# A macaron block of two mixture-of-experts layers around linear attention: a new order in the expert loops

**Profiler page.** How to read it: one execution, slowest core, us unless ns; L and a number is a source line. 1 busy time by engine, 2 the same in 40 slices (tenths; PEclk the granted TensorE clock), 3 DMA queues, 4 the chain that set the end, 5 groups by cost and what they waited for, 6 DMA issues and landing times.

```text
span 764.9 us, 15328 instructions
## 1 busy us (share of the span) xinstructions
PE 706.8 (92%) x5773; PEld 539.6 (71%) x5773; DVE 506.8 (66%) x1146; ACT 377.8 (49%) x593; POOL 305.7 (40%) x264
## 2 busy tenths in 40 slices
PE   6849999999999997999999999967999999999995
PEld 3327877777877884777878777744778778778874
DVE  7565667667667654569777876656676666676762
ACT  2436356366366333565555556321653663663660
POOL 5144457457467522010011100035064665674642
PEclk9969999999999999999999999997999999999998
DMA  9819833423421106221022101113214224322000
GB/s 303 251 30 403 277 91 104 141 89 96 141 90 40 35 21 245 65 84 57 28 85 82 55 28 56 57 55 121 75 64 135 85 84 138 96 90 89 8 2 0
DMA packets 52127, 76.45 MB, mean 100 GB/s; under 512 B 6174, under 2 KB 44388, under 8 KB 51752
## 3 DMA queue, kind: packets, MB, share of 16 engines
q1 hardware_dynamic: 44392, 62.25, 24.8%
q0 software_dynamic: 7680, 13.46, 5.6%
HBM read 60.16 MB, written 27.33 MB: 114 GB/s over the span
## 4 chain that ended last, share of the span: by engine, by line
PE 62%; DVE 9%; issue 8%; POOL 7%; DMA 6%; ACT 5%; POOLq 0%; SPq 0%; DVEq 0%; ACTq 0%
PE ps L861 18%; PE ps L1040 14%; PE ps L1028 13%; PE ps L1045 7%; DMA xe<-tok,slot_id 4%; POOL xe L601 4%; PE ps L1009 2%; PE ps L1114 2%; POOL w_hi L610 2%; PE ps L889 2%; DVE w_lo L1502 2%; PE ps L880 1%; ACT r_xn_both L770 1%; DMA b_sb<-in_L_ffn_b_dram 1%; ACT arena L770 1%
## 5 line engine op out<-in xcount | busy, mean ns | idle before, releaser
L1516 DVE TENSOR_TENSOR arena<-r_xn_both,arena 128x640 f16<-128x640 f32 x128 | 115.9, 907 | 84.9 <-ACT r_xn_both L770 78.6
L770 ACT ACTIVATE arena<-ps,b_cols 128x640 f16<-128x640 f32 x128 | 101.6, 794 | 113.5 <-PE ps L1028 76.6
L601 POOL DMA_INDIRECT xe<-tok,slot_id x80 | 101.0, 1263 | 53.1 <-issue 53.1
L1028 PE MATMUL ps<-xT_lo,w_hi 128*128 128x320 f16 x512 | 112.4, 301 | 0.0
L1028 PE MATMUL ps<-xT_hi,w_hi 128*128 128x320 f16 x512 | 112.3, 301 | 0.0
L1028 PE MATMUL ps<-xT_hi,w_lo 128*128 128x320 f16 x512 | 112.0, 301 | 0.0
L770 ACT ACTIVATE r_xn_both<-ps,b_cols 128x640 f32<-128x640 f32 x128 | 100.8, 787 | 0.0
L1040 PE MATMUL ps<-w_hi,arena 128*128 128x256 f16 x640 | 84.9, 273 | 8.0 <-DVE w_lo L1502 8.0
L610 POOL TENSOR_SCALAR w_hi<-w_sb 128x1024 f16<-128x1024 f32 x32 | 89.1, 2813 | 0.3
L1040 PE MATMUL ps<-w_lo,arena 128*128 128x256 f16 x640 | 84.7, 273 | 0.0
L1045 PE MATMUL ps<-w_hi,arena 128*128 128x256 f16 x640 | 80.3, 273 | 0.0
(11 more groups left out here) (221 smaller groups left out, 1274.4 us busy)
## 6 DMA issues: line engine op xcount, KB each, us to landing
w_sb<-in_L_ffn_w_dram SPq DMA_DIRECT2D x32, 1024.0 KB, 5.9
tok<-rows_first SPq DMA_DIRECT2D x2, 2064.0 KB, 10.4
tok<-rows SPq DMA_DIRECT2D x8, 516.0 KB, 3.3
rows_first<-in_L_attn_x_dram SPq DMA_DIRECT2D x8, 512.0 KB, 7.5
out_dram<-rows SPq DMA_DIRECT2D x8, 512.0 KB, 3.0
x<-x_rows SPq DMA_DIRECT2D x7, 512.0 KB, 3.8
b_sb<-in_L_ffn_b_dram SPq DMA_DIRECT2D x2, 1024.0 KB
xe<-tok,slot_id POOLq DMA_INDIRECT x80, 3.2
```

The costliest lines, as they stand in the source:

```text
L601: pool.indirect_dma_start(xe[n % 2][:, s, :], None, tok[ph], bass.IndirectOffsetOnAxis(ap=slot_id[:, e * NS + s:e * NS + s + 1], axis=0), ...
L770: nc.scalar.activation(dst.rearrange("p (a t) -> p a t", a=2), ps[:, b:b + 2, 0:HALF], ACT.Relu, scale=H_SCALE / W_SCALE, bias=b1_cols[:, ...
L1028: mm = nc.tensor.matmul(ps[:, b + a, 0:HALF], w_part[:, k, m * P:(m + 1) * P], x_part[:, k, a * HALF:(a + 1) * HALF], start=(k == 0 and i ...
L1516: nc.vector.tensor_tensor(hT_lo[:, m, :], h_full[:, m % 2, :], hT_hi[:, m, :], ALU.subtract).then_inc(s_hlo, 1)
```

**Old kernel.**

| what | value |
|---|---|
| time, median of 3 runs (range) | 765.39 us (764.72 to 767.72) |
| time of the profiled execution, its span | 766.6 us, 764.9 us |
| TensorE (PE) busy | 706.8 us, 92% of the span |
| DVE, ScalarE (ACT), GpSimd (POOL) busy | 506.8, 377.8, 305.7 us |
| chain that ended last: PE, DVE, issue, POOL, DMA, ACT | 62%, 9%, 8%, 7%, 6%, 5% |
| gathers of slot tiles (line 601), 80 of them | 101.0 us on POOL, mean 1263 ns |
| mean granted TensorE clock | 0.974 of full speed |

**Task.**

```python
def _ffn(x, wg, w1, b1, w2, b2):
    tokens = x.reshape(-1, 256)
    gates = softmax(tokens @ wg)
    expert = argmax(gates)                      # top 1
    pos = position of the token in its expert's queue
    keep = pos < 640
    dispatched = gather of the kept tokens by expert and pos      # 8 x 640 x 256
    h = relu(einsum('ecm,emf->ecf', dispatched, w1) + b1)
    y = einsum('ecf,efm->ecm', h, w2) + b2
    return (gate * y) put back at each kept token's row, 0 elsewhere

x = x + 0.5 * _ffn(layernorm(x), ...)
x = x + linear_attention(layernorm(x), ...)     # 16 heads of 16, feature map exp(R x - |x|^2 / 2)
x = x + 0.5 * _ffn(layernorm(x), ...)
```

**Modification.**

- `w1_high` and `w1_low` of an expert layer's first expert are made during the routing: in the first layer between `first_copy` and `first_choose`, in the second in the tail of attention.
- In the first layer's routing DVE makes three of four lane one-hots of each half and ScalarE one, instead of two each; `first_counts(1)` stands ahead of the slot table.
- DVE makes the gates' one-hots after the first expert's slots are normalized and split, and TensorE multiplies them (`gate_table`) after the first expert's `hidden`, into another bank.
- Eighteen warming products ahead of the first slots' transposes become twelve ahead and six behind.
- `expert_out` multiplies w2_hi for two slot tiles first, and then w2_lo and h's low half; the next expert's transposes are split over two slot tiles; DVE's order among `slot_add`, `slots_norm`, `w1_low` and `slots_T_low` changes.
- Warming products in attention read the projections' weights instead of w1_hi.

The diff, cut to its core:

```diff
             def first_lane(g):
-                for i in (2, 3):
-                    ...
+                for j in range(NJ):
+                    ins = nc.scalar.activation(lane_away[:, g, j, :], lane[:, :], ACT.Abs, scale=-1.0,
+                                               bias=f_row(g, 4)[:, HB - 1, j:j + 1])
...
             for n in range(HB + 1, NBAT):
                 first_copy(n)
+                if n > HB + 1:
+                    w1_high(0, 0, 0, n - HB - 2, n - HB - 1)
+            first_lane(0)
             first_experts(1)
             first_exp(0)
-            first_lane(0)
...
-            w1_high(0, 0, 0)
             slots_T(0, 0, 0)
...
+                if r == NBAT:
+                    w1_high(E, E // 2, E)
                 if late:
                     route_norm(n - 1, h, r - 1)
...
             first_back(1)
+            first_counts(1)
...
-            slot_table(0, 0, NT // 2)
-            first_counts(1)
-            slot_table(0, NT // 2, NT)
+            slot_table(0, 0, NT)
...
-                pe.wait_ge(s_w2lo, 2 * (n + 1))
+                pe.wait_ge(s_w2hi, 2 * (n + 1))
                 pe.wait_ge(s_hhi, FM * (n + 1) - 1)
                 if r >= 1:
                     pe.wait_ge(s_yb, NS * n)
-                if r % E == 0:
-                    pe.wait_ge(s_slot_gate, r // E + 1)
-                high_part(0, 0, FM - 1)
+                for s in range(2):
+                    high_part(s, w2_hi, 0, FM - 1)
                 pe.wait_ge(s_hhi, FM * (n + 1))
-                high_part(0, FM - 1, FM)
-                high_part(1, 0, FM)
+                for s in range(2):
+                    high_part(s, w2_hi, FM - 1, FM)
+                pe.wait_ge(s_w2lo, 2 * (n + 1))
+                for s in range(2):
+                    high_part(s, w2_lo, 0, FM)
                 pe.wait_ge(s_hlo, FM * (n + 1))
-                low_part(0)
-                low_part(1)
+                for s in range(2):
+                    low_part(s)
                 for s in range(2, NS):
                     pe.wait_ge(s_yb, NS * n + s - 1)
-                    if s == SLOT_PIECES[1][0] + 1 and r % E != E - 1:
-                        slots_T(n + 1, h, r + 1)
-                    high_part(s, 0, FM)
+                    if s == NS - 2 and r % E == 0:
+                        pe.wait_ge(s_slot_gate, r // E + 1)
+                    if s == NS - 2 and r % E != E - 1:
+                        slots_T(n + 1, h, r + 1, 0, 1)
+                    elif s == NS - 1 and r % E != E - 1:
+                        slots_T(n + 1, h, r + 1, 1, (NS + 1) // 2)
+                    for w_part in (w2_hi, w2_lo):
+                        high_part(s, w_part, 0, FM)
                     low_part(s)
 
             def expert(n, h, r):
                 hidden(n, h, r)
+                if r % E == 0:
+                    pe.wait_ge(s_hf, FM * n + FM - 2)
+                    gate_table(r // E)
                 expert_out(n, h, r)
...
             keep_warm(5, WARM_ROUTED[0])
-            slots_T(0, 0, 0)
-            gate_table(0)
+            slots_T(0, 0, 0, 0, (NS + 1) // 2)
+            keep_warm(5, WARM_SLOTS)
...
-            first_choose(0)
-            first_place(0)
-            first_choose(1)
-            first_place(1)
+            for g in range(2):
+                first_choose(g)
+                w1_low(0, 0, 0, g)
+                first_place(g)
...
-                for s in range(NS):
-                    slot_add(n, h, r, s)
-                    if r % E != E - 1:
-                        ...
+                more = r % E != E - 1
+                if more:
+                    w1_low(n + 1, hn, r + 1, 0)
+                if r % E == 0:
+                    slot_gates_in(r // E)
+                    dve.wait_ge(s_b2load, 16 * (r // E + 1))
+                slot_add(n, h, r, 0)
+                slot_add(n, h, r, 1)
+                if more:
+                    for i in range(2):
+                        slots_norm(n + 1, hn, r + 1, i)
+                    w1_low(n + 1, hn, r + 1, 1)
+                slot_add(n, h, r, 2)
+                if more:
+                    slots_T_low(n + 1, hn, r + 1, 0, 1)
+                slot_add(n, h, r, 3)
+                if more:
+                    slots_T_low(n + 1, hn, r + 1, 1, (NS + 1) // 2)
+                slot_add(n, h, r, 4)
 
             def first_slots(n, h, r):
-                for k in range(KD):
-                    w1_low(n, h, r, k)
-                gate_halves(n // E)
-                slots_norm(n, h, r, 0)
+                for i in range(2):
+                    slots_norm(n, h, r, i)
+                slots_T_low(n, h, r, 0, (NS + 1) // 2)
                 gates_hot(n // E)
-                slots_norm(n, h, r, 1)
-                slots_T_low(n, h, r)
...
                 if late:
                     route_shift(b, hb, rb)
+                if r == NBAT:
+                    for k in range(KD):
+                        w1_low(E, E // 2, E, k)
+                if late:
                     route_low(b, hb, rb)
```

More of the change, by code:

```diff
@@ L197, in macaron_kernel @@
                     for v in (a_xn[:, :, :].rearrange("p j d -> p (j d)"), b2_sb[:, :, :].rearrange("p e d -> p (e d)"))]
-        lane_away = halves(xs[:, :, :].rearrange("p s d -> p (s d)"))[:, 0:4 * NJ * P].rearrange(
-            "p (i j q) -> p i j q", i=4, j=NJ)
+        lane_away = halves(xs[:, :, :].rearrange("p s d -> p (s d)"))[:, 0:2 * NJ * P].rearrange(
+            "p (i j q) -> p i j q", i=2, j=NJ)
         gate_hot = [halves(x1[i][:, :, :].rearrange("p j d -> p (j d)"))[:, 0:NT * E * NS].rearrange(
@@ L376, in macaron_kernel @@
         HB = NBAT // 2
-        F_BANKS, F_EXPERTS, F_LOGITS, F_COUNTS, F_SUM, TAB, GATES = [0, 4], [2, 3], [6, 2], [7, 3], 7, 5, 4
+        F_BANKS, F_EXPERTS, F_LOGITS, F_COUNTS, F_SUM, TAB, GATES = [0, 4], [2, 3], [6, 2], [7, 3], 7, 5, 7
         SLOT_PIECES = [(0, 2), (2, NS)]
         ROW_PIECES = [(0, NJ // 2), (NJ // 2, NJ)]
-        WARM_ROUTED, WARM_X1, WARM_TAIL = [18, 18], [24, 9], [7, 8, 18, 9]
+        WARM_ROUTED, WARM_SLOTS, WARM_X1, WARM_TAIL = [12, 12], 6, [24, 9], [7, 8, 18, 9]
         H_BANKS = [0, 2, 6]
@@ L694, in first_lane, with w1_high @@
                 act.wait_ge(s_fstep, F_STEPS * (g + 1))
-                for i in (2, 3):
[L696 to L702, removed]
+                for j in range(NJ):
+                    ins = nc.scalar.activation(lane_away[:, g, j, :], lane[:, :], ACT.Abs, scale=-1.0,
+                                               bias=f_row(g, 4)[:, HB - 1, j:j + 1])
+                ins.then_inc(s_lane_part, 1)
+                act.wait_ge(s_lane_part, g + 1)
+                nc.scalar.activation(lane_hot[g * HB + HB - 1], lane_away[:, g, :, :], ACT.Relu,
+                                     scale=-1.0, bias=ones[:, 0:1]).then_inc(s_lane_act, 1)
+            def w1_high(n, h, r, first=0, last=KD):
+                act.wait_ge(s_w1[r % 2], 16 * (h + 1))
+                if r >= 1:
+                    act.wait_ge(s_h, FM * n)
+                for k in range(first, last):
+                    nc.scalar.activation(w1_hi[:, k, :], w1_sb[r % 2][:, k, :], ACT.Copy,
+                                         scale=W_SCALE).then_inc(s_w1hi, 1)
             act.wait_ge(s_const, N_CONST)
@@ L751, in slots_T @@
                                    ).then_inc(s_xhi, 1)
[L753 to L756, removed]
-                for k in range(KD):
-                    nc.scalar.activation(w1_hi[:, k, :], w1_sb[r % 2][:, k, :], ACT.Copy,
-                                         scale=W_SCALE).then_inc(s_w1hi, 1)
             def relu(n, h, r):
@@ L851, in _ @@
             steps(act, 0, 3, NBAT - 1, NBAT + 2, attend)
-            w1_high(E, E // 2, E)
             slots_T(E, E // 2, E)
@@ L862, in product, with keep_warm @@
                 return mm
-            def keep_warm(bank, products):
+            def keep_warm(bank, products, of=w1_hi[:, 0, :]):
                 for _ in range(products):
-                    nc.tensor.matmul(ps[:, bank, :], w1_hi[:, 0, 0:P], w1_hi[:, 0, 0:4 * P], start=True, stop=True)
+                    nc.tensor.matmul(ps[:, bank, :], of[:, 0:P], of[:, 0:4 * P], start=True, stop=True)
+            projection = wT_hi[:, 0, :, :].rearrange("p k d -> p (k d)")
             pe.wait_ge(s_const, N_CONST)
@@ L940, in slot_table @@
                         if ph == 1:
-                            pe.wait_ge(s_lane_hot, HB + n + 1)
-                        elif n % HB < 2:
-                            pe.wait_ge(s_lane_hot, n // HB * 2 + n % HB + 1)
+                            pe.wait_ge(s_lane_hot, 2 * (HB - 1) + n + 1)
+                        elif n % HB < HB - 1:
+                            pe.wait_ge(s_lane_hot, n - n // HB + 1)
                         else:
-                            pe.wait_ge(s_lane_act, n // HB * 2 + n % HB - 1)
+                            pe.wait_ge(s_lane_act, n // HB + 1)
```

(55 more changed lines are left out.)

**Effect.** Change in run time: -1.6%.

The kernel after the change takes 753.12 us (median of 6 runs, 751.98 to 755.83) where the one before takes 765.12 us in the same comparison (763.43 to 768.54): a ratio of 0.9838, with an interval from 0.981 to 0.9867. That is 12.0 us less, inside the range, and 3 us more than the 9 us that were forecast.

The account below looks back on a forecast made before the run. TensorE, busy 92% of the span, was taken to bound the kernel in the expert loops. The terms -8.0 - 2 + 4 - 2 - 1 gave -9 us, so 756.5 us, between 752.5 and 761.0.

Parts of the forecast that it names:

- w2_hi first covers all 8.0 us of the wait for w2_lo: Start of each second product: w2_hi products of two slot tiles first hide the wait in 16 experts, minus 8.0 us.
- The count of 28 products ahead of w2_lo: Second product of each expert: 28 w2_hi products run before w2_lo is needed, covering a wait of at most 1.0 us.
- Both evictions first, and the split, take off about 2 of 3.2 us: Ahead of the slot transposes: evictions before the next slots' norm and split transposes cut TensorE's eviction wait, minus 2 us.
- the first term: Start of each second product: running w2_hi products first removes TensorE's wait for w2_lo, minus 8.0 us.
- The bare gate tables cost 4 us, the starts and the clock bring 3 back: Both routings: gate products bare behind first w1 products, plus 4 us; first routing's start minus 2, earlier clock rise minus 1.
- The slot numbers come an estimated 1 us earlier: Before the first expert: three one-hots by DVE and one by ScalarE shorten TensorE's waits, slot numbers 1 us earlier.
- The gathers land 2 us earlier, and the warming products eat 1 of it: First routing: with DVE quiet the last gathered tiles land about 2 us earlier; six further warming products take back 1.
- The clock rises before the first w1 products rather than in them: Around the first w1 products: TensorE's clock rises ahead of them instead of during them, minus 1 us.
- The feared late eviction by VectorE's longer queue: First slot tiles, 14 experts: eviction 1 us late; with bare gate tables, ends near 770 us; chance of slower 0.04.

**Why the prediction was right in its sum, and which terms were off.**

The forecast was 756.5 us from 765.4; measured were 753.1 from 765.1. The direction and the range held, and the main cause is the one that was named first: TensorE no longer waits for the low half of w2. With that wait alone put back, the changed kernel took 764.3 us, 0.9963 of the kernel before, where the whole change has 0.9838. But its removal does not work alone, and that the prediction did not see. In the profiles the stretches of the 14 later experts became 13.5 us shorter where 10 were forecast, and all the rest came to nothing where a cost of 1 was forecast.

- **w2_hi first covers all 8.0 us of the wait for w2_lo.** Covered it was, and it was worth more: from the first w1 to the first w2 product, the 14 experts after a layer's first became 9.3 us shorter in sum, 0.67 us each, where the row of waits shows 7.07 us (8.0 less 0.93 for the two first experts). The row counts from the modelled end of the last product. In one expert the start that would have followed at 246.31 came at 246.78, 0.47 us late, and the row says 0.31. The count of 28 products ahead of w2_lo was wrong: there are 16, from 73.73 to 75.47 in the first expert, and their 1.74 us still cover the longest wait of 1.0.
- **Both evictions first, and the split, take off about 2 of 3.2 us.** This term was mis-sized, and it is the step that failed: I priced the wait as it stood in the trace, while the first term was about to make it grow. The next expert's last gather mostly began 1.7 to 1.9 us after the first w2 product before; with the new w2 order alone in the old kernel TensorE came there 0.67 us sooner, and the gather began mostly 2.3 to 2.4 us after it. VectorE's waits for gathers, with the second tile's eviction behind them, rose from 3.4 to 5.8 us, the wait for the eviction from 3.2 to 5.9 us, and the kernel took 760.2 us. With VectorE's old order and the unsplit transposes put back into the changed kernel, the wait for the eviction rose to 9.8 us and the kernel took 765.1 us, 0.9979 of the kernel before; with the longest of these waits, 2.6 us, came 3.4 us at a granted clock of 0.50 (1.2 GHz), which cost 1.4 us. With the second eviction ahead of the norm added to the w2 order, 755.4 us; with the w2 order, VectorE's whole new order and the split transposes, and the old routing, 750.9 us. The two parts are not a sum: of the gain of 1.62%, taking back the one leaves 0.37% and taking back the other 0.21%.
- **The bare gate tables cost 4 us, the starts and the clock bring 3 back.** In sum this was close. From the slot numbers to the first w2 product both layers together became 0.8 us longer, the first slot numbers came 1.2 us earlier, and two waits for w2_lo (0.53 and 0.40 us, with 0.16 us of drain each) went in the same stretches: 0.8 - 1.2 + 1.25, so 0.85 us of cost where 1 was forecast. But moving the gates loses by itself. With the gates back in their old place the fifth gather took 2.05 us again, and still the first w1 product came 13.5 us after the slot numbers, as in the changed kernel; the two stretches were 1.6 and 1.3 us shorter, and the kernel took 750.2 us. There the 64 products had run while ScalarE and VectorE split the last slots, when TensorE had nothing else to do; behind the first w1 products they take 1.62 us up to the next product, and six warming products fill the place that they left: in the first layer w1 waits 1.1 us for them after its last operand is ready.
- **The slot numbers come an estimated 1 us earlier.** 1.2 us: with three one-hots by VectorE and one by ScalarE the last of them ends at 42.92 instead of 44.30. No run takes this by itself.
- **The gathers land 2 us earlier, and the warming products eat 1 of it.** Counted from the slot numbers, the fifth gather started 0.9 us earlier, as the second took 1.00 us for 1.88 (before, it began beside VectorE's w1_low), and it took 1.00 us for 2.05 itself, so 2 us. The first w1 product came at 58.16 for 60.09, and 1.2 of these 1.9 us had come with the slot numbers: 0.7 us of the 2 reached it, as the warming products took 1.1.
- **The clock rises before the first w1 products rather than in them.** It still rose in them, but sooner: the granted clock was 0.50 of full speed (1.2 GHz) in the first 2.6 us of w1 products before and in the first 1.8 us after, and 1.00 (2.4 GHz) from there on; in the second layer it was low for 1.5 us and for 0.4 us. In each case TensorE had stood for about 3 us ahead of the last transposes. Two w1 products took 0.53 us at the low clock and 0.27 at the high one, so this brings 0.4 and 0.5 us, about the 1 us of the forecast. That it fits is luck. In three more profiles with the old routing and only the loops changed the clock was low for 1.7 to 2.6 us of w1 products in the first layer and for 0 to 2.2 in the second, so a change of this size is no more than the spread; and around the first layer's first w1 products it was low for 6.8 us in all after the change and for 3.4 before, so that the last six transposes ahead of them took 1.34 us up to the next product instead of 0.92.

The feared late eviction by VectorE's longer queue did not come: the stretch from w2 to the next w1 product is 14.2 us in 11 of 14 experts.

**What to carry to other kernels.**

When a wait of the engine that bounds the kernel goes, the engines that feed it have less time, so the waits that stay have to be priced at the new pace: here 3.2 us became 5.9 with the w2 order alone. Put what the bounding engine waits for ahead of whatever itself waits for a transfer in the same queue: that one swap, on top of the w2 order, brought the kernel from 760.2 to 755.4 us. Splitting the work that needs the transfer, together with the new places of the other VectorE work, brought it to 750.9; how much of this is the split was not measured. And try the parts of a change apart as well as together: the loops alone were as good as the best, and the moved gate products cost 2.9 us in the profiles, which the gain of the whole had covered.

**What the runs showed of the hardware that was not expected.**

VectorE and GpSimd slow each other in pairs of instructions that share no data, and it matters which of the two began first. Of the changed kernel's 80 gathers 55 began on GpSimd while VectorE ran an instruction with two inputs in SBUF. Each took longer than the 1.00 us of an undisturbed one by what that instruction still had to run, to within 0.13 us: 1.62 us beside a one-hot of the gates with 0.74 us left, and in the kernel before 2.05 us beside one with 1.18 us left. A gather that began 0.57 us ahead of such a one-hot took 1.00 us. The two conversions of w2 behind the moved one-hots took 3.14 us (0.51 us of the second one-hot left) and 3.39 us (0.76 us left of a subtraction of h's halves) instead of 2.80 and 2.78; moving VectorE's work moved the loss, and did not take it away. The other way round, such a subtraction, 0.82 us by itself, took 1.37 us where it began 0.38 us into a conversion. The Trainium skill, page "SBUF — State Buffer", section "Who interferes with whom", says that a VectorE instruction with two SBUF inputs contends with a GpSimd instruction that reads SBUF; the one-hots have two such inputs and the conversions read SBUF, and this trace agrees (3.14 for 2.80 us).

In the row of waits an idle TensorE is counted from the modelled end of its last product, 0.16 us after the moment at which the next could have started (0.47 less 0.31). The Trainium skill, page "TensorE: Matmul & The Clock Gate", section "Step-by-step: what each phase is for", says that the drain of one matmul overlaps the filling of the next, so that a single one costs more than one of a stream. The 0.16 us are of that kind, but they hang on the modelled end, and no run here times a product alone. Over 16 waits it makes 2.6 us that no row shows.
